# Last three turns of a software-pipelined layer: tile 30 scatters ahead of tile 31's gather, its coefficients in halves, tile 29 gathered in one run with its output in another bank

## What was changed

The new constant `LATE` is 30. In turn 33 TensorE gathers all four quarters of tile 29 in one run ahead of `hidden`, where the last two stood behind it. The output of tile 29 is accumulated in the bank `bD` and no longer in `bG0`. In turn 34 TensorE scatters tile 30 first and gathers tile 31 behind it; the transpose of tile 31's slots (`slots_T`) stands between the third and fourth scatter. VectorE computes the coefficients of tiles 30 and 31 by halves of the token pairs, each half with semaphores of its own, and scatter 0 waits for the first halves alone. In turn 34 tile 31's slot gates and one-hot comparisons and tile 29's residual move behind tile 30's coefficients, and on ScalarE tile 31's slot copies move behind tile 30's coefficient copies.

```diff
@@ -193,7 +193,7 @@
             "e_ok rci_ok rh_ok rdup_ok dif_ok ex_ok exs_ok exr_ok p_ok sm_pe sm_ok rows_out "
 
             "rows_in0 rows_in1 hotrT0 hotrT1 hotr_in0 hotr_in1 hotc g_pe0 g_pe1 g_pe2 g_pe3 gm0 gm1 gm2 gm3 zs0 zs1 zs2 zs3 zp_ok zt_ok u_ok uh1 uh2 uh3 ul_ok "
-            "uc0 uc1 uc2 w_pe0 w_pe1 w_pe2 w_pe3 w_sb0 w_sb1 w_sb2 w_sb3 out_pe y_ok y_out0 y_out1"
+            "uc0 uc1 uc2 uc_first0 uc_first1 uc_first2 w_pe0 w_pe1 w_pe2 w_pe3 w_sb0 w_sb1 w_sb2 w_sb3 out_pe y_ok y_out0 y_out1"
         ).split()}
 
         class Tile:
@@ -231,6 +231,11 @@
                     self.eng.wait_ge(S[name], 16 * self.pair)
 
         DEPTH = 5
+
+        LATE = TILES - 2
+
+        def out_bank(t):
+            return bD if t == LATE - 1 else bG0
 
         def one_turn(eng, turn, i):
 
@@ -667,7 +672,7 @@
                         keep_x1()
                 if Ct and Ct.t == 0:
                     expert_exp(B)
-                if B and not A:
+                if B and not A and not B.last:
                     slots_sm()
                 if Ct:
                     coef_copy(0)
@@ -677,7 +682,7 @@
                     coef_copy(3)
                 if B and B.last:
                     keep_x1()
-                if A and B:
+                if A and B or B and B.last:
                     slots_sm()
                 if Fw and Fw.last:
                     repeat_top(Fw)
@@ -725,16 +730,16 @@
                     B.wait_dma(f"rows_in{part}")
                     nc.vector.tensor_scalar(rT, rT, p_iota[:, 0:1], None, ALU.is_equal).then_inc(S[f"hotrT{part}"], 1)
 
-                def coef_parts(n):
+                def coef_parts(n, qs=slice(0, Q), done="uc"):
 
                     Ct.wait(f"uh{n + 1}")
                     Ct.free("w_pe3")
                     for half in range(2):
                         rows = slice(64 * half, 64 * half + 64)
-                        last = nc.vector.tensor_tensor(uc[rows, n, :, C * half:C * half + C].rearrange("s q (c b) -> s q c b", b=2),
-                                                       hot_c[rows, :, :].rearrange("s q (c b) -> s q c b", b=2),
-                                                       u_h[rows, n, :, :].unsqueeze(2).to_broadcast([64, Q, C // 2, 2]), ALU.mult)
-                    last.then_inc(S[f"uc{n}"], 1)
+                        last = nc.vector.tensor_tensor(uc[rows, n, qs, C * half:C * half + C].rearrange("s q (c b) -> s q c b", b=2),
+                                                       hot_c[rows, qs, :].rearrange("s q (c b) -> s q c b", b=2),
+                                                       u_h[rows, n, qs, :].unsqueeze(2).to_broadcast([64, qs.stop - qs.start, C // 2, 2]), ALU.mult)
+                    last.then_inc(S[f"{done}{n}"], 1)
 
                 def scores_max(half):
                     A.wait("s_pe")
@@ -813,7 +818,7 @@
                 def residual(T, xs):
                     T.wait("out_pe")
                     T.wait("x1k_ok")
-                    nc.vector.scalar_tensor_tensor(x1k[:, xs, :], bG0[:, 0:DM], gates[:, 1:2], x1k[:, xs, :],
+                    nc.vector.scalar_tensor_tensor(x1k[:, xs, :], out_bank(T.t)[:, 0:DM], gates[:, 1:2], x1k[:, xs, :],
                                                    ALU.mult, ALU.add).then_inc(S["y_ok"], 1)
 
                 def decode_keys(T):
@@ -974,8 +979,6 @@
                     gathered(2)
                     gathered_sum(1)
                     gathered(3)
-                    if B and B.last:
-                        residual(Tile(dve, Ct.t - 1), side)
                     gathered_sum(2)
                     gathered_sum(3)
                     Ct.wait("zs3")
@@ -987,7 +990,7 @@
                     row_sums()
                 if A and not Fw:
                     copy_weights(dve, WDN[0])
-                if B and Ct and not A:
+                if B and Ct and not A and not B.last:
                     gates_of_slots()
                 if Ct:
 
@@ -1003,12 +1006,19 @@
                 if Ct:
                     Ct.wait("uh2")
                     nc.vector.tensor_tensor(u_h[:, 2, :, :], u_l[:, :].unsqueeze(2).to_broadcast([128, Q, 2]), u_h[:, 1, :, :], ALU.subtract).then_inc(S["uh3"], 1)
+                    if not Ct.late:
+                        for n in range(3):
+                            coef_parts(n)
+                    else:
+                        for n in range(3):
+                            coef_parts(n, slice(0, Q // 2), "uc_first")
+                        for n in range(3):
+                            coef_parts(n, slice(Q // 2, Q))
                     if B and B.last:
+                        gates_of_slots()
                         hot_T(0)
                         hot_T(1)
-                    coef_parts(0)
-                    coef_parts(1)
-                    coef_parts(2)
+                        residual(Tile(dve, Ct.t - 1), side)
                 if Ct and Ct.t == 0:
                     best_numbers(B)
                     decode(B)
@@ -1110,7 +1120,10 @@
 
                 def scatter(k):
 
-                    if k == 0:
+                    if k == 0 and Ct.late:
+                        for n in range(3):
+                            pe.wait_ge(S[f"uc_first{n}"], Ct.t - LATE + 1)
+                    if k == (2 if Ct.late else 0):
                         for n in range(3):
                             Ct.wait(f"uc{n}")
                     Ct.wait_dma(f"hotr_in{k // 2}")
@@ -1121,8 +1134,6 @@
                         Ct.wait(f"gm{k}")
                     elif not Ct.late:
                         Ct.wait(f"gm{k + 2}")
-                    elif k == 0:
-                        Ct.free("y_ok")
                     for q in range(16 * k, 16 * k + 16):
                         for n in range(3):
                             last = mm(bank[:, 32 * (q - 16 * k):32 * (q - 16 * k) + 32], (last_r_parts if Ct.last else hot_r_parts)[k // 2][:, q % (Q // 2), :], uc[:, n, q, :],
@@ -1333,7 +1344,7 @@
                     for n in WUP[:2]:
                         transpose_weights(n)
                 if Ct and not Ct.late:
-                    for k in range(1, 4 if A else 2):
+                    for k in range(1, 4):
                         gather(Ct, cs, k)
                 if A and not (Fw and Ct):
                     probs_T(0)
@@ -1344,8 +1355,6 @@
                     hidden(0)
                     hidden(1)
                 if Fw and Fw.last:
-                    gather(Ct, cs, 2)
-                    gather(Ct, cs, 3)
                     similarity(0)
                     similarity(1)
                 if A and Fw and Ct:
@@ -1368,17 +1377,19 @@
                     dense(2)
                 if Fw and Ct:
                     dense(3)
-                if B and Ct and not A:
+                if B and Ct and not A and not B.last:
                     slots_T()
-                if B and B.last:
-                    for k in range(4):
-                        gather(B, side, k)
                 if Ct:
                     scatter(0)
                     scatter(1)
                     scatter(2)
+                if B and B.last:
+                    slots_T()
                 if Ct:
                     scatter(3)
+                if B and B.last:
+                    for k in range(4):
+                        gather(B, side, k)
                 if A and (Ct or not Fw):
                     output()
                 if A and not Fw:
@@ -1401,7 +1412,7 @@
                                 normed_T()
                             if L:
                                 inputs_T(L, 1 - side)
-                        last = mm(bG0[:, 0:DM], coef[:, c, :, :].rearrange("r h q -> r (h q)"), ue[:, c, :], start=(c == 0), stop=(c == C - 1))
+                        last = mm(out_bank(Ct.t)[:, 0:DM], coef[:, c, :, :].rearrange("r h q -> r (h q)"), ue[:, c, :], start=(c == 0), stop=(c == C - 1))
                     last.then_inc(S["out_pe"], 1)
                 if not Ct:
                     normed_T()
```

## What the kernel has to compute

```python
h = act(einsum('btd,cd->btc', hidden, W_up) + b_up)
h = einsum('btc,pc->btp', h, W_down) + b_down
q = einsum('btp,rp->btr', h, W_q).reshape(b, t, 2, 8, 64).transpose(2, 0, 1, 3, 4)
sim = einsum('pbthn,hkpn->pbthk', q, keys)
scores, idx = top_k(sim, 8)                       # per half of the key
all_scores = sx[..., :, None] + sy[..., None, :]
all_indices = ix[..., :, None] * 45 + iy[..., None, :]
sc, pk = top_k(all_scores, 8)
indices = take_along_axis(all_indices, pk)        # 8 heads x 8 experts a token, of 2048
z = einsum('btd,bthkd->bthk', h, down_embed[indices])
z = silu(z * softmax(sc))
out = einsum('bthk,bthkd->btd', z, up_embed[indices])
...
x = x + tanh(g_xattn) * attention(layernorm(x), ctx)
x = x + tanh(g_ffn) * ffn(layernorm(x))
```

## Where the time went without the edit

| what | value |
|---|---|
| time, median of 3 | 1145.55 us (1144.88 to 1146.0) |
| profiled execution, its own time | 1147.3 us |
| its span in the trace | 1145.5 us |
| TensorE busy | 1102.8 us (96%) |
| VectorE busy | 981.1 us (86%) |
| ScalarE / GpSimd busy | 766.4 us (67%) / 330.9 us (29%) |
| TensorE busy in 1100 to 1125 us of the span | 1.14, 4.51, 3.28, 2.26, 4.68 us of each 5 us |
| granted TensorE clock in the same five stretches | 0.67, 0.64, 0.70, 0.84, 0.50 |

### One profiled run, no edit

One profiled execution on the slowest core, in us unless ns is written; L12 is line 12 of the kernel. 1 busy time (PEld: TensorE's weight loads), 2 busy tenths in 40 slices (PEclk: granted clock), 3 DMA queues, 4 the chain that ended last, 5 costly groups with the idle time before them and its releaser, 6 DMA issues.

```text
span 1145.5 us, 48007 instructions
## 1 busy us (share of the span) xinstructions
PE 1102.8 (96%) x19164; PEld 1003.2 (88%) x19164; DVE 981.1 (86%) x4212; ACT 766.4 (67%) x2582; POOL 330.9 (29%) x151
## 2 busy tenths in 40 slices
PE   6989999999999999999999999999999999999868
PEld 4778899999999999999998999898999999899857
DVE  3589988889888888988888988878998888898882
ACT  5785777766677766668776667766667776666411
POOL 4132223332322333232233232233232233322210
PEclk9999999999999999999999999999999999999988
DMA  9053856556445656644665654555654564665590
GB/s 236 11 136 96 178 145 161 114 135 158 123 130 149 161 93 157 149 126 126 160 146 103 161 127 123 149 131 119 161 129 118 152 162 102 147 150 122 123 217 11
DMA packets 304948, 154.53 MB, mean 135 GB/s; under 512 B 282735, under 2 KB 295895, under 8 KB 296535
## 3 DMA queue, kind: packets, MB, share of 16 engines
q1 hardware_dynamic: 304727, 151.47, 54.8%
HBM read 79.62 MB, written 4.72 MB: 74 GB/s over the span
## 4 chain that ended last, share of the span: by engine, by line
PE 90%; DVE 5%; issue 2%; SPq 1%; ACT 1%; DMA 1%; DVEq 0%; ACTq 0%
PE bank L1404 18%; PE bank L1128 14%; PE bank L1107 13%; PE bank L1141 10%; PE bank L1174 9%; PE bank L1261 5%; PE bank L1182 3%; PE bank L1224 3%; PE bank L1236 3%; PE bank L1162 2%; PE bank L1198 2%; PE bank L1275 2%; PE bank L1251 1%; PE bank L1157 1%; PE bank L1240 1%
## 5 line engine op out<-in xcount | busy, mean ns | idle before, releaser
L1404 PE MATMUL bank<-ue,coef 128*128 128x256 f32 x1024 | 234.5, 383 | 1.4 <-ACT coef L449 1.4
L1404 PEld LDWEIGHTS bank<-ue,coef 128*128 128x128 f32 x1024 | 192.1, 192 | 28.1 <-ACT coef L449 1.6
L386 POOL TENSOR_TENSOR rstd<-veps,minus_half 128x1 f32<-128x1 f32 x32 | 66.1, 2067 | 441.3 <-DVE veps L878 441.3
L376 POOL TENSOR_TENSOR zll<-zl 128x2048 bf16<-128x2048 f32 x32 | 115.2, 3602 | 197.8 <-DVE r_h L856 182.0
L1128 PE MATMUL bank<-uc,hot_r 128*128 128x32 bf16 x5952 | 156.0, 177 | 11.2 <-issue 11.0
L1128 PEld LDWEIGHTS bank<-uc,hot_r 128*128 128x128 bf16 x5952 | 152.7, 96 | 16.0 <-issue 12.7
L1107 PEld LDWEIGHTS bank<-z,hot_rT 128*128 128x128 bf16 x1984 | 151.1, 96 | 11.7 <-issue 11.6
L713 DVE TENSOR_TENSOR picked<-bank,hot_c 64x256 f32<-64x256 f32 x256 | 108.1, 422 | 57.6 <-PE bank L1107 46.5
L1107 PE MATMUL bank<-z,hot_rT 128*128 128x32 bf16 x1984 | 156.3, 177 | 0.9 <-issue 0.7
L487 ACT ACTIVATE P<-bank,smax 128x64 f32<-128x64 f32 x512 | 152.3, 352 | 5.1 <-DVE smax L741 4.2
L1107 PE MATMUL bank<-zl,hot_rT 128*128 128x32 bf16 x1984 | 155.7, 176 | 0.0
(11 more groups left out here) (162 smaller groups left out, 2156.9 us busy)
## 6 DMA issues: line engine op xcount, KB each, us to landing
hot_rT<-expert_rows SPq DMA_DIRECT2D x62, 1024.0 KB, 6.6
xt<-in_x SPq DMA_DIRECT2D x32, 128.0 KB, 2.5
out<-x1k SPq DMA_DIRECT2D x32, 128.0 KB, 2.2
ct<-in_ctx SPq DMA_DIRECT2D x32, 64.0 KB, 2.5
ue<-in_L_ffn_up_embed SPq DMA_DIRECT2D x1, 2048.0 KB, 13.2
z<-in_L_ffn_W_up SPq DMA_DIRECT2D x1, 1024.0 KB, 6.7
expert_rows<-r_h SPq DMA_DIRECT2D x64, 8.0 KB, 1.8
WupT<-expert_rows SPq DMA_DIRECT2D x1, 1024.0 KB, 4.6
```

The lines of the kernel that those rows point to most:

```text
L376: nc.gpsimd.tensor_tensor(zll[:, zs, :, :], zl[:, zs, :, :], top_half(zl[:, zs, :, :]), ALU.subtract).then_inc(S["zll_ok"], 1)
L386: nc.gpsimd.tensor_tensor(rstd[:, :], veps[:, :], minus_half[:, :], ALU.pow).then_inc(S["rstd_ok"], 1)
L1404: last = mm(bG0[:, 0:DM], coef[:, c, :, :].rearrange("r h q -> r (h q)"), ue[:, c, :], start=(c == 0), stop=(c == C - 1))
```

## Measured

Run time stayed within half a per cent, down by 0.37%.

The changed kernel takes 1141.07 us (median of 7 runs, 1139.77 to 1145.28) where the kernel before took 1146.0 us (median of 7, 1144.88 to 1148.11). The ratio is 0.9963, with a 95% interval of 0.9946 to 0.9980: faster by about 0.4%, a little over half of what was forecast.

A forecast was written before the change was run, and what follows sets the result against it. Bound by TensorE nearly everywhere, but in turn 34 TensorE waits for VectorE. From 1145.55 us, a gain of 8.4 us, with one small stall included, gave 1137.6 us, range 1134.8 to 1141.2 us.

The forecast's parts named there:

- The main cause of the gain: Turn 34, VectorE: tile 30's coefficients start at about 1101.2 us, not 1106.68 us, no longer behind tile 31's one-hot comparisons.
- TensorE's side of the sum: Turn 34: tile 30's scatter 5.5 us, tile 31's gather 5.3 us, output product 7.2 us to 1121.7 us; gain 8.4 us.
- The step that failed: Turn 34: tile 31's columns start near 1111.3 us, its first coefficients near 1121.6 us, just as TensorE comes free.
- Half of the coefficients: Turn 34, VectorE: tile 30's scatter starts half of 4.22 us after its coefficients start, near 1103.6 us.
- the forecast chain: Turn 34 to the end, small stall left out: output product ends at 1121.7 us, the 15.4 us tail stays.
- the stated time: The whole kernel: 1137.6 us, one small stall included.
- Turn 33: Gains nothing: values summed some 1.7 us earlier, but similarities behind the whole gather hold back tanh, so coefficients start as before.
- The rival of the prediction: Turn 34: half clock in output product (2.6 us), two 2.38 us stalls: 1144.6 us, no change; chance of within 0.2%: 0.04.

## Review

### Why the prediction was half right

- **What was forecast.** 1137.6 us, a ratio of 0.9931 to the kernel before; measured were 1141.07 us and a ratio of 0.9963. The direction and the mechanism of the gain were right, but the gain was forecast nearly twice too large, because one step was wrong. The range, 1134.8 to 1141.2 us, was drawn for a kernel before at 1145.55 us, which makes it 0.9906 to 0.9962; measured against its own kernel before (1146.0 us), the result lies just outside.
- **The main cause of the gain, and it was foreseen.** Before, tile 30's coefficients on VectorE stood behind one-hot comparisons of tile 31 that waited for a transfer, and TensorE could not scatter tile 30. With tile 30's work put ahead, its coefficients started 41.0 us after turn 33's first up product, where it had been 46.3 us (forecast 40.8), and its scatter at 43.8 us, where it had been 50.7 us (forecast 43.2). The output product behind it ran at full clock, 7.0 us and not 9.78 us, and ended at 61.6 us, where it had been 69.7 us (forecast 61.3). TensorE's side of the sum held within 0.6 us at each point. That the output product would run at the full clock was assumed in the sum without a reason, and in part this was luck: it did so behind a pause of 0.54 us in tile 31's gather, and took 8.69 us in a kernel where that pause was 2.44 us.
- **The step that failed.** The prediction said that tile 31's own chain keeps up, with its columns starting near 1111.3 us, at 50.9 us in the same count; they started at 54.2 us. It had counted what VectorE saves by the residual's move, but not followed whom the residual serves. The residual of tile 29 feeds a store; the store must land before ScalarE's `keep_x1` may overwrite the same buffer for tile 31; and ScalarE copies tile 31's slots behind `keep_x1`, which VectorE needs for the columns. The move of the residual behind four other pieces of work brought this store onto the path. ScalarE waited 3.04 us for it, VectorE 4.28 us for ScalarE, and TensorE 3.35 us ahead of the last scatter.
- **That this is the cause, runs show.** With ScalarE's slot copies alone put ahead of `keep_x1`, so that they don't stand behind the store, the time was 1136.81 us (ratio 0.9932, the 0.9931 that was forecast), and TensorE's wait ahead of the last scatter was 0.20 us. With the residual alone moved ahead of tile 31's gates and comparisons, ScalarE as it was, it was 1137.28 us (ratio 0.9938), and TensorE didn't wait there at all.
- **Two smaller terms.** Half of the coefficients was taken as half of 4.22 us. But twelve half-sized instructions take 5.26 us, since half the elements cost 422 ns and not half of 686 ns; so first halves came 0.5 us later on both tiles. The Trainium skill says in "VectorE: DVE Perf Modes", in the section on the trn2 errata, that VectorE's operations from SBUF pay a fixed extra latency for each instruction; the trace agrees, with 158 ns of the 686 that halving doesn't touch. And the last scatter took 5.38 us and not 4.81 us. It ran at a granted clock of 0.50 behind TensorE's wait, but most of this goes with the halves: at a clock of 1.00 it took 5.21 us with them and 4.81 us with whole coefficients. From turn 33's first up product to the end, the forecast chain was 4.3 us short: 0.3 us up to the output product's end (with a pause of 0.54 us in it, for which the stated time had allowed about 0.5 us more), 3.35 us of waiting and 0.6 us of scatter. Against the stated time, with that allowance, it is 3.8 us.
- **Turn 33** was foreseen rightly: tile 29's coefficients start 14.43 us after the up product, where it had been 14.36 us. With the gather alone split again, they start at 14.36 us.
- **The rival of the prediction**, half clock and pauses in turn 34, came true in its parts but not in its place. In the changed kernel TensorE paused 3.65 us in tile 30's gather, and tile 29's output product took 8.6 us; both ended 1.7 us before tile 30's coefficients were there, so they cost nothing.
- **What the coefficient halves bring.** With whole coefficients the changed kernel was at a ratio of 0.9977, 1.9 us longer in the traces. With the slot copies ahead of `keep_x1` in both, whole coefficients took 4.6 us more than halves (ratios 0.9988 and 0.9932). Only 1.6 us of that is the later start of tile 30's scatter. The larger part is a longer pause of TensorE in tile 31's gather (2.44 us and not 0.24 us) and a slower output product behind it. In the changed kernel the halves cost something too: they hold VectorE 1.05 us longer ahead of the residual, so the store starts later, while they bring ScalarE to `keep_x1` earlier. With whole coefficients `keep_x1` didn't wait for the store.
- **Left open.** The two profiled executions differ by 2.2 us ahead of the change, in equal code; about 0.65 us of it is there with the first weights' transfer (3.63 us where it was 2.98 us). Where the rest comes from was not followed. Each stretch inside a kernel is read from one profiled execution.

### What to carry to other kernels

When an instruction is moved back, list what waits for its result on every queue, the wait of the next writer of its buffer for a store included, and time that chain as carefully as the engine that is freed. A copy into a buffer that must first be stored belongs behind everything that others wait for on its engine: two swapped steps of 0.4 and 1.0 us were worth 3.6 us here, where the store was waited for, and next to nothing with whole coefficients, where it had landed. And half-sized instructions start a consumer earlier, but here at 422 ns for a half against 686 ns for the whole.

### What the runs showed of the hardware

TensorE stopped several times with no semaphore to wait for, behind nearly the same count of products of its program. In turn 34 the pause comes behind 131 or 132 products of what stands second there, tile 30's scatter before the change and tile 31's gather after it. It was 2.38 us before the change and 0.54 us after it. With the slot copies ahead of `keep_x1` it was 0.24 us, and 0.73 us with the residual moved ahead; with whole coefficients it was 3.08 us, and 2.44 us with the slot copies ahead as well.

Two pauses in a row lie about 126 products apart, so take the product that far ahead of a pause, here the gather's seventh, and ask when the DMA transposes of one-hot rows began. In the changed kernel, and in the one with the slot copies ahead, tile 31's began at 1112.87 us and 1108.98 us, 1.2 us after the seventh product started (pauses of 0.54 and 0.24 us). Where they had begun 0.5 us before it, the pause was 0.73 us; 1.2 us before, 2.44 us; 1.7 us before, 3.08 us. Before the change the second of them had begun 2.9 us before the scatter's seventh product, and the pause was 2.38 us. In tile 30's gather TensorE stops behind the 168th product, and there the 42nd is the one to look at: with the transposes begun 0.8 to 0.9 us before it, the pause was 0.11 us (before the change) and 1.04 us (with tile 29's gather split again); 1.0 us before, 1.92 us; 1.2 to 1.3 us before, 3.3 to 3.65 us in five traces. Holding the transposes back, all else equal, took the pause in tile 31's gather from 2.44 to 0.50 us, so the transposes lengthen it, in one execution of each kernel. That it is instructions that TensorE lacks is inferred. The page of the changed kernel has a queue of instruction transfers among the DMA queues:

```profile
q1 hardware_dynamic: 304727, 151.47, 55.3%
q8 instruction: 153, 2.51, 0.9%
```

That is 16.4 KB a packet. The Trainium skill says in "Runtime: NRT & Kernel Launch", under "Instruction fetch mechanics", that each engine refills its instruction memory in 16 KiB blocks of 256 instructions by a DMA queue of its own, and that this is mostly hidden. The packet size agrees, and so does the distance of about 126 products, each a weight load and a product, between two pauses. Hidden it was not where transposes had begun a microsecond or so ahead: then a pause was up to 3.65 us long.

The granted clock often fell behind such pauses. Behind the 2.44 us pause the granted clock was 0.66 over the next 5 us, a mean of the levels 2.4 and 1.2 GHz, and the output product took 8.69 us; behind a pause of 0.24 us the same product took 7.00 us, at a clock of 1.00. Behind the wait of 3.35 us ahead of the last scatter it was 0.50 over the scatter's 5.4 us. It doesn't follow the pauses alone: in the kernel with the transposes held back it was 1.00 right behind a wait of 1.55 us and 0.66 only 5 us later.
